# A transformer block on eight cores: the normalization stage rewritten, token rows scattered from where they lie, four expert visits placed among the attention

### What is the reference?

```python
xn  = layernorm(x)                       # [4, 2048, 2048]
q, k, v = xn @ Wq.T, xn @ Wk.T, xn @ Wv.T     # 16 heads of q, 4 of k and v, 128 wide
q, k = elu(rope(q)) + 1, elu(rope(k)) + 1
# causal linear attention: state += k v^T, z += k
attn = (q @ state) / (q @ z + 1e-6)
attn = attn @ Wo.T
probs = softmax(xn @ router_w.T)         # 8 experts, the top 2, weights renormalized
routed = sum over the two: combine * (silu(xn @ w_gate) * (xn @ w_up)) @ w_down   # 1408 wide
shared = sigmoid(xn @ shared_gate_w) * (silu(xn @ sw_gate) * (xn @ sw_up)) @ sw_down  # 5632 wide
out = x + attn + routed + shared
```

### Which lines change?

The normalization runs as a pipeline of ten turns: statistics by `bn_stats`/`bn_aggr` on VectorE, prefix rows normalized to bf16 (`pslot`) and transposed in bf16 into two banks, main rows normalized in place (in `oa`, float32) and transposed through four banks; ScalarE evicts all of the transposes, VectorE casts the transposed main chunk to `XN` with one copy, and the router's matmuls of a chunk come one turn later. The store of `xn_rows` and its loads are gone: the scatter reads `oa` itself (float32 in, bf16 out), and the rope tables of the main rows are loaded behind the scatter of chunk 4. `rk` moves to the middle of the prefix projections. ScalarE evicts `vp`, and rope's rotated copy has two buffers. Of the ring, the first piece kept in U is one that the normalization does not use. `EARLY` goes from 3 to 4; early visits begin one cell sooner; after them `wo` 0 comes before the next visit's `rx`, and its two first row loads come before five of the eight loads of the residual.

```diff
-EARLY = 3
+EARLY = 4
...
-    order = [("pj", n, 0) for n in range(N_PK)] + [("rk", 0, 0)] + [("vp", 0, ct) for ct in range(TCH)]
+    order = [("pj", n, 0) for n in range(N_PK)] + [("vp", 0, ct) for ct in range(TCH)]
+    order.insert(N_PK // 2, ("rk", 0, 0))
...
-        if q == 3:
+        if q == 1:
             cell.append(("sx", 0, 0))
...
-    ahead = 5
+    ahead = 4
...
-    order += [("rx", EARLY, s) for s in range(VSUB[EARLY])]
-    order += [("wo", fq, 0) for fq in range(4)]
+    for fq in range(4):
+        order.append(("wo", fq, 0))
+        if fq == 0:
+            order += [("rx", EARLY, s) for s in range(VSUB[EARLY])]
...
+            def turn_prefix(q):
+                t.wait_ge(s_xnp, q + 1)
+                for hh in range(2):
+                    if q:
+                        t.wait_ge(s_ev_p, 2 * (q - 1) + hh + 1)
+                    bank = PT if hh == 0 else PT2
+                    for k in range(8):
+                        ic = hh * 8 + k
+                        ins = t.transpose(bank[:, k * 128:(k + 1) * 128], pslot(q)[:, ic * 128:(ic + 1) * 128],
+                                          IDB[:, :])
+                    ins.then_inc(s_tpp, 1)
+
+            def turn_main(q):
+                t.wait_ge(s_xnm, q + 1)
+                for r in range(4):
+                    if q:
+                        t.wait_ge(s_ev_a, 4 * (q - 1) + r + 1)
+                    for k in range(4):
+                        ic = 4 * r + k
+                        ins = t.transpose(PS[r][:, k * 128:(k + 1) * 128], oa(q, ic * 128, (ic + 1) * 128), ID32[:, :])
+                    ins.then_inc(s_tpm, 1)
...
+            for q in range(TCH):
+                turn_prefix(q)
+                turn_main(q)
+                if q:
+                    route(q - 1)
+            route(TCH - 1)
...
+            def statistics(q, main):
+                k = 2 * q + main
+                v.wait_ge(s_xm[q] if main else s_xp[q % 3], 16 if main else 16 * (q // 3 + 1))
+                src = oa(q) if main else xslot(q)
+                b0 = main * 24
+                for r in range(4):
+                    v.bn_stats(BNS[:, b0 + 6 * r:b0 + 6 * r + 6], src[:, r * 512:(r + 1) * 512])
+                v.drain()
+                v.bn_aggr(STAT[:, 4 * k:4 * k + 2], BNS[:, b0:b0 + 24]).then_inc(s_var, 1)
...
+            for it in range(TCH + 2):
+                for main in (0, 1):
+                    if it < TCH:
+                        statistics(it, main)
+                    if 1 <= it <= TCH:
+                        normalize(it - 1, main)
+                if it >= 2:
+                    q = it - 2
+                    v.wait_ge(s_ev_a, 4 * q + 4)
+                    v.tensor_copy(lnT(XN, q, 0, ICH), tslot(q)).then_inc(s_ev_v, 1)
...
             def scatter():
-                g.dma_start(cossin("q", 0, NT), d_cos.ap()).then_inc(s_csm, 16)
-                g.dma_start(cossin("q", NT, 2 * NT), d_sin.ap()).then_inc(s_csm, 16)
                 g.wait_ge(s_route, 1)
                 g.wait_ge(s_zero, 16)
-                for ct in range(TCH):
-                    g.wait_ge(s_stg[ct], 16)
+                g.wait_ge(s_xnm, TCH)
+                for ct in (4, 5, 6, 7, 0, 1, 2, 3):
                     for k in range(2):
                         g.indirect_dma_start(
                             d_xg.ap(), bass.IndirectOffsetOnAxis(ap=SLOT[:, 8 * k + ct:8 * k + ct + 1], axis=0),
-                            stage(ct), None).then_inc(s_scat, 16)
+                            oa(ct), None).then_inc(s_scat4 if ct == 4 else s_scat, 16)
+                g.wait_ge(s_scat4, 32)
+                g.dma_start(cossin("q", 0, NT), d_cos.ap()).then_inc(s_csm, 16)
+                g.dma_start(cossin("q", NT, 2 * NT), d_sin.ap()).then_inc(s_csm, 16)
...
-            sy.wait_ge(s_xn, 2 * TCH)
-            for ct in range(TCH):
-                sy.wait_ge(s_xd[ct % 2], 16 * (ct // 2 + 1))
-                sy.dma_start(stage(ct), d_xn[ct * 128:(ct + 1) * 128, :]).then_inc(s_stg[ct], 16)
...
-                    for ct in WO_CT[3:]:
-                        reload_x(ct)
                     sy.wait_ge(s_oev, KVH * TCH)
                     sy.wait_ge(s_sacc, 2 * (2 * TCH - 1))
                     load_x(xs)
                     load_x(xs + 1)
+                    for ct in WO_CT[3:]:
+                        reload_x(ct)
```

More of the change, by code:

```diff
@@ L247, in build_program @@
     d_out = nc.dram_tensor("out", [NT, DM], F32, kind="ExternalOutput")
-    d_xn = nc.dram_tensor("xn_rows", [NT, DM], BF16, kind="Internal")
     d_xg = nc.dram_tensor("x_slots", [NSLOT, DM], BF16, kind="Internal")
@@ L276, in build_program @@
     YSTB = YST.bitcast(BF16)
+    EPS2 = nc.alloc_sbuf_tensor("EPS2", [128, 1], F32)
     GSR = nc.alloc_sbuf_tensor("GSR", [128, 2 * VM], F32)
@@ L283, in build_program @@
     SIG = nc.alloc_sbuf_tensor("SIG", [128, TCH], F32)
-    STAT = nc.alloc_sbuf_tensor("STAT", [128, 16 * 8], F32)
+    STAT = nc.alloc_sbuf_tensor("STAT", [128, 16 * 4], F32)
+    BNS = nc.alloc_sbuf_tensor("BNS", [128, 2 * 24], F32)
     T2 = nc.alloc_sbuf_tensor("T2", [128, 32], F32)
@@ L292, in build_program @@
     PT = nc.alloc_psum_tensor("pt", [128, 1024], BF16)
+    PT2 = PS[6].bitcast(BF16)
     def oa(ct, lo=0, hi=DM):
@@ L299, in xslot, with tslot, pslot, lnT @@
         return WA32[:, (k % 3) * 2048:(k % 3 + 1) * 2048]
-    def uslot(k, lo=0, hi=2048):
+    def tslot(k, lo=0, hi=2048):
         return U[:, (k % 2) * 2048 + lo:(k % 2) * 2048 + hi]
-    def lnT(t, ct, q):
-        return bass.AP(t, (q * 4) * NT + ct * 128, [[t.shape[1], 128], [NT, 4], [1, 128]])
+    def pslot(k):
+        return KV[:, (k % 2) * 2048:(k % 2 + 1) * 2048]
+    def lnT(t, ct, ic, n):
+        return bass.AP(t, ic * NT + ct * 128, [[t.shape[1], 128], [NT, n], [1, 128]])
     A1_32 = A1.bitcast(F32)
@@ L326, in piece @@
         k = n % NRING
-        return WA[:, k * PIECE:k * PIECE + width] if k < 6 else UB[:, (k - 6) * PIECE:(k - 6) * PIECE + width]
+        if k < 6:
+            return WA[:, k * PIECE:k * PIECE + width]
+        u = (4, 0, 1, 2, 3)[k - 6]
+        return UB[:, u * PIECE:u * PIECE + width]
     N_EARLY_X = sum(VSUB[:EARLY])
@@ L334, in xrow @@
         return TRASH[:, :] if n % 2 == 0 else ST[:, 0:2048]
-    def stage(ct):
-        lo = 20480 + 2048 * ct if ct < 6 else 2048 * (ct - 6)
-        return OAB[:, lo:lo + 2048]
     def cossin(kind, lo, hi):
@@ L370, in gbc @@
         return bass.AP(t, col, [[t.shape[1], 128], [1, TCH], [0, NE]])
[L373 to L377, removed]
     def bc(t, col, s1, n1, s2, n2):
@@ L395, in build_program @@
         s_init = sem("state_zeroed")
[L396 to L401, removed]
+        s_var, s_rstd = sem("variances"), sem("rstds")
+        s_xnp, s_xnm = sem("prefix_normalized"), sem("main_normalized")
+        s_tpp, s_tpm = sem("prefix_transposed"), sem("main_transposed")
+        s_ev_p, s_ev_v, s_ev_a = sem("prefix_evicted"), sem("main_evicted_dve"), sem("main_evicted_act")
         s_rmm, s_lg = sem("router_mm"), sem("logits_kept")
@@ L413, in build_program @@
         s_woev, s_sig = sem("wo_added"), sem("gate_sigmoid")
-        s_xd = [sem("xn_rows%d_stored" % i) for i in range(2)]
         s_zt, s_zero = sem("zeros_ready"), sem("x_slots_zeroed")
         s_route, s_rank = sem("slots_ready"), sem("rank_mm")
-        s_stg, s_scat = [sem("xn_staged%d" % i) for i in range(TCH)], sem("xn_scattered")
+        s_scat, s_scat4 = sem("xn_scattered"), sem("xn_scattered4")
         s_piece = [sem("piece%d_loaded" % i) for i in range(NRING)]
@@ L430, in prog_tensor @@
             t.wait_ge(s_c32, 80)
[L431 to L457, removed]
@@ new lines, in turn_main, with route @@
+            def turn_main(q):
[7 more added lines that the diff above has]
+                    ins.then_inc(s_tpm, 1)
+            def route(q):
+                t.wait_ge(s_ev_a, 4 * q + 4)
+                if q:
+                    t.wait_ge(s_lg, q)
@@ L458, in prog_tensor @@
                 for ic in range(ICH):
-                    ins = t.matmul(PS[4][:, 0:NE + 1], uslot(qc + 1, ic * 128, (ic + 1) * 128),
+                    ins = t.matmul(PS[4][:, 0:NE + 1], tslot(q, ic * 128, (ic + 1) * 128),
                                    RT32[:, ic * (NE + 1):(ic + 1) * (NE + 1)], start=(ic == 0), stop=(ic == ICH - 1))
                 ins.then_inc(s_rmm, 1)
+            t.wait_ge(s_cbf, 48)
+            for q in range(TCH):
+                turn_prefix(q)
+                turn_main(q)
+                if q:
+                    route(q - 1)
@@ L471, in banks_free @@
                     t.wait_ge(s_vev, before(n, "vp"))
+                if n == 0:
+                    t.wait_ge(s_ev_v, TCH)
+                    t.wait_ge(s_ev_a, 4 * TCH)
+                    t.wait_ge(s_ev_p, 2 * TCH)
             def project(n, i, p):
@@ L477, in project @@
                     loaded(p)
-                if SCHED[n - 1][0] == "vp":
```

(147 more changed lines are left out.)

### Where does the old version spend its time?

The page is one execution under the profiler, slowest core; times in us unless marked ns, Lnnn a source line. Parts: engine busy times, 40 slices in busy tenths (PEclk is TensorE's granted clock), DMA queues, the critical chain, the costliest instruction groups (busy, mean ns, idle before and its releaser), DMA issues.

```text
span 2726.6 us, 32926 instructions; the slowest of 8 cores (2701.6 to 2726.6 us)
## 1 busy us (share of the span) xinstructions
PE 2382.2 (87%) x12436; PEld 1212.8 (44%) x12436; DVE 584.2 (21%) x1082; ACT 480.2 (18%) x767; POOL 503.5 (18%) x609
## 2 busy tenths in 40 slices
PE   3558859997989929999998999979897989999999
PEld 3554324443444414444544464545544444444444
DVE  3432444322222101110100001111000211044212
ACT  4331224423434400011110101001010000100000
POOL 0001201112212100122222131312222132212000
PEclk9657979999999959999999999999998989999999
DMA  9728935649989883599999999899999999986643
GB/s 280 235 47 172 250 78 89 105 68 177 149 156 147 141 206 55 90 168 186 170 194 169 185 171 183 147 172 167 165 173 169 153 155 168 169 214 177 101 80 119
DMA packets 124360, 422.48 MB, mean 155 GB/s; under 512 B 13872, under 2 KB 14384, under 8 KB 119088
## 3 DMA queue, kind: packets, MB, share of 16 engines
q0 software_dynamic: 87120, 315.23, 70.0%
q1 hardware_dynamic: 26720, 79.98, 9.1%
q10 hardware_dynamic: 10368, 25.17, 3.0%
HBM read 634.86 MB, written 71.30 MB: 259 GB/s over the span
## 4 chain that ended last, share of the span: by engine, by line
PE 76%; DMA 12%; DVE 4%; issue 3%; ACT 2%; DVEq 2%; ACTq 0%; POOL 0%; SPq 0%; POOLq 0%
PE ps L655 22%; PE ps L672 11%; PE ps L636 11%; PE ps L615 8%; PE ps L623 8%; PE ps L586 4%; PE ps L484 4%; DMA WA<-sw_gate_up 3%; PE ps L505 2%; PE ps L459 2%; PE ps L451 1%; DMA TRASH<-x_slots 1%; DMA WA<-sw_down_b 1%; DMA U<-sw_gate_up 1%; PE pt L600 1%
## 5 line engine op out<-in xcount | busy, mean ns | idle before, releaser
L655 PE MATMUL ps<-XN,WA 128*128 128x512 bf16 x1536 | 337.2, 380 | 5.4 <-DMA WA<-sw_gate_up 5.4
L655 PE MATMUL ps<-XN,U 128*128 128x512 bf16 x1280 | 284.6, 383 | 7.9 <-DMA U<-sw_gate_up 6.0
L655 PEld LDWEIGHTS ps<-XN,WA 128*128 128x128 bf16 x1536 | 150.1, 98 | 186.8 <-issue 9.1
L1215 POOL DMA_INDIRECT WA<-w_gate_up,U x131 | 124.3, 949 | 404.2 <-PE ps L655 79.8
L655 PEld LDWEIGHTS ps<-XN,U 128*128 128x128 bf16 x1280 | 125.8, 99 | 160.8 <-issue 15.0
L672 PE MATMUL ps<-WA,A 128*128 128x512 bf16 x792 | 182.1, 387 | 9.5 <-DMA U<-sw_down_b 6.0
L971 DVE TENSOR_TENSOR A<-GS,ps 128x512 bf16<-128x512 f32 x88 | 60.5, 687 | 604.7 <-PE ps L655 604.7
L1215 POOL DMA_INDIRECT U<-w_gate_up,U x111 | 105.5, 950 | 351.4 <-PE ps L655 82.2
L1134 ACT ACTIVATE GS<-ps 128x512 f32<-128x512 f32 x88 | 52.5, 597 | 591.4 <-PE ps L655 591.4
L672 PE MATMUL ps<-U,A 128*128 128x512 bf16 x616 | 143.8, 388 | 12.7 <-DMA WA<-sw_down_b 8.7
L1143 ACT COPY YST<-ps 128x512 f32<-128x512 f32 x128 | 74.9, 586 | 435.3 <-PE ps L636 399.1
(11 more groups left out here) (219 smaller groups left out, 2775.8 us busy)
## 6 DMA issues: line engine op xcount, KB each, us to landing
WA<-sw_gate_up POOLq DMA_DIRECT2D x48, 512.0 KB, 22.8
U<-sw_gate_up POOLq DMA_DIRECT2D x40, 512.0 KB, 20.7
OA<-x_main SPq DMA_DIRECT2D x16, 1024.0 KB, 24.5
x_slots<-YST SPq DMA_DIRECT2D x1, 16384.0 KB, 62.8
y_slots<-YST SPq DMA_DIRECT2D x64, 256.0 KB, 10.2
y_slots<-YST ACTq DMA_DIRECT2D x64, 256.0 KB, 9.8
WA<-sw_down_a POOLq DMA_DIRECT2D x18, 512.0 KB, 19.5
WA<-x_prefix ACTq DMA_DIRECT2D x8, 1024.0 KB, 10.2
```

What stands on the lines that cost most here:

```text
L655: ins = t.matmul(PS[PAIRS[k % 2][half]][:, :], piece(p + half)[:, ic * 128:(ic + 1) * 128], XN[:, ic * NT + tt * 512:ic * NT + tt * 512 + ...
L1215: g.indirect_dma_start(piece(n, width), None, src.ap(), bass.IndirectOffsetOnAxis(ap=U32I[:, col:col + 1], axis=0)).then_inc(s_piece[n % N ...
```

### How fast was the old version?

| what | value |
|---|---|
| time, three runs | 2736.59, 2847.29, 3081.70 us (median 2847.29) |
| profiled execution, own time | 2728.13 us |
| its span (slowest core) | 2726.6 us |
| spans of the eight cores | 2701.6 to 2726.6 us |
| granted TensorE clock, cores | 0.932 to 0.939 |
| TensorE matmul busy | 2382.2 us (87%) |
| VectorE / ScalarE / GpSimd busy | 584.2 / 480.2 / 503.5 us |
| chain that ended last | TensorE 76%, DMA 12%, VectorE 4%, issue 3% |

### What was predicted before the run?

The prediction saw normalization stages waiting on each other with no engine full, and TensorE setting the pace once pipelined. From 2737 us, 60 + 30 + 10 = 100 us less gives 2637 us; predicted 2640, range 2580 to 2705.

### Did it help?

Run time went down by 2.5%.

The changed kernel is faster: ratio 0.9747 of the time before, 95% interval 0.9727 to 0.9768. It took 2663.12 to 2676.10 us, the kernel before about 2737 us. The profiled executions took 2668.49 and 2728.13 us. The spans of the cores are 2644.8 to 2666.9 us after, on average 61 us shorter than before.

The account below looks back on a forecast made before the run.

Parts of the forecast that it names:

- The router done 60 us earlier: Normalization: pipelining removes some 80 us over eight chunk pairs, about 20 return in filling and draining; router done some 60 earlier.
- TensorE sets the pace at about 13 us plus handoffs, 14 to 15 in all: Normalization: with stages overlapped, TensorE limits each chunk pair to 14 to 15 us, against 25.5 us before.
- bf16 halving the prefix set: Normalization: bf16 should halve the prefix set of transposes on TensorE; two sets took about 4 us.
- The value projection 60 us earlier: After the router: row store goes, value-weight load hides behind the projections, so value projection starts about 60 us earlier.
- The scatter reads float32, twice the bytes, but should be done when the first visit wants its rows: Scatter ahead of the first visit: twice the bytes, but done in time; no loss counted in the sum.
- 30 us at the output projection: End of attention: one output-projection block ahead and earlier row loads gain 30 us of TensorE's 35.69 us wait.
- 10 us from the fourth visit: Fourth visit moved among the attention: fills some idle time there, gaining 10 us.
- The rival story: Early visits wait for scatter, fourth visit's weights crowd attention's; 60 to 80 us given back, about 2710 us; within 2%: 0.14.
- an allowance for filling: Normalization: about 20 us of the some 80 us removed come back in filling and draining the deeper pipeline.

### Why was the prediction right, and where its steps failed?

The main cause of the outcome is the pipelined normalization. The router's matmuls end at 162.4 us instead of 222.0 (mean of the cores), and the kernel ends 61.1 us earlier. With the new normalization and its scatter, evictions and rope buffer alone, all else in the old order, the kernel took 0.9753 of the time before, against 0.9747 for the whole change. What the pipeline's overlap, the new statistics and the removed store each bring of the 59.6 us was not parted. The time (2663 to 2676 us) is in the range of 2580 to 2705 us, and some 30 us above the 2640 predicted. By term:

- **The router done 60 us earlier: the size right, the reason wrong.** It came out at 59.6 us. But the step "TensorE sets the pace at about 13 us plus handoffs, 14 to 15 in all" failed. While chunks are being loaded the pace is about 20 us, because ScalarE issues the next prefix load only behind the turn's statistics, so that its 11 to 13 us of transfer stand in the chain; VectorE is idle for up to 7.4 us of them. With the load issued at the turn's start the pace was 13.8 us and the router ended another 20.0 us earlier; the kernel took 0.9671 of the time before. What made up for it is luck: from the first router matmul to the last group's start the pipeline saves 66 us (109.1 us on core 2, against 175.1 us on core 3 before) where the prediction had some 80, and it loses 7.5 us in filling (48.7 against 41.2 us) where the prediction had set 20 aside. The Trainium skill's page "Trainium Kernel Development and Optimization", Best Practices, asks for DMA to overlap compute by double buffering. Three buffers were there in both versions; the runs add that the issue has to come early as well.
- **bf16 halving the prefix set: it did on TensorE (0.88 us for 8 transposes, 3.65 us for 16 in float32), and brought next to nothing.** With those transposes back in float32 the router ended at 162.7 us, 0.3 us later than in the changed kernel and 2.0 us later than in a kernel with bf16 on the same chip.
- **The value projection 60 us earlier: held.** 4.4 us less are lost between the router and projection 8, on top of the 59.6. The store of the rows and its loads, which stood in the chain with 33.98 us, were hidden behind the prefix projections, as the prediction had it.
- **"The scatter reads float32, twice the bytes, but should be done when the first visit wants its rows": priced at nothing, this step failed, with 16.3 us.** The rows were there in time (the last landed at 236.8 us, the visit's first transposes start at 292.07 us, core 2). But the step looked at who reads the rows, not at what stands behind the scatter in GpSimd's queue. The queue took nothing more from 212.87 to 237.23 us, when the last scatter had landed, and the weights of projection 12 landed at 260.3 (core 2). With the scatter alone moved from ahead of projection 12 to behind projection 15 nothing was lost there (-0.3 against 16.0 us), and the kernel took 0.9702. The page "Perfetto Trace Analysis" of the Trainium skill, section "Per-instruction lifecycle", says of DMAs issued from GpSimd that the profiled interval covers the writing of descriptors and not the movement of data, and that the descriptor buffer may fill. The trace agrees with the first: an instruction of 0.95 us, and 4.6 to 24.8 us to the landing. It is consistent with the second, which no run here isolates.
- **30 us at the output projection: 20 to 24.** The loss there fell from 52.8 to 28.9 us, and with the order put back alone it was 48.9 us. What stays is the residual's load, 40.72 us in the chain, which VectorE waits for before it evicts the slot rows. The prediction counted the TensorE work that fills the wait and not that the output projection's first block needs this load itself.
- **10 us from the fourth visit: none.** The loss behind the start of the output projection's second block did not fall (99.9 to 102.3 us), and with the visit put back the kernel took 0.9633 of the time before. It is no gain; whether it costs up to 8 us stays open.
- **Not in the sum: 8.1 us more lost among the attention.** This is in the main the standing queue once more. With the scatter moved behind projection 15, 79.8 us were lost there, against 84.8 us on the same chip with the scatter in its new place. With the normalization alone, where the scatter stands behind projection 15 too but goes out 10 us later (204.35 against 194.89 us, core 2), 85.2 us were lost, and 7.9 of the 8.0 us more than before lie ahead of projection 16, whose weights were asked for behind the standing queue.

Counted by stretch: 60 + 30 + 10 = 100 us were predicted and 61 came (mean of the cores; by the ratio of the slowest cores it is 2.5% of 2737, 69 us). 16 went to the weights behind the scatter, 8 among the attention (some 5 of them the scatter's too), 6 at the output projection, 12 at the fourth visit and behind; 4 were gained in the first projections. The rival story, early visits waiting for the scatter and for crowded weights, named the right transfer but the wrong one waiting for it: a projection's weights, not the visit.

### What carries over to other kernels?

In a pipeline look at when each load is issued and not only at how many buffers it has: an issue that stands behind computation in the issuing engine's program can put the whole transfer into every turn's chain, here 13 of 20 us. A burst of sixteen indirect transfers held back whatever the same queue was to ask for next by 24 us here, so put the loads that are needed soonest ahead of it. And check a correct total by its terms: here a pace that was wrong and an allowance for filling that was wrong cancelled by luck.

### What did the hardware show that was not expected?

- GpSimd's queue took 14 or 16 scatters of 128 rows, then nothing until those in flight had landed, in the kernel before (10.84 us) and after (24.36 us), though by the landings no semaphore that the program waits for was missing. Scatters land one every 2.5 us from float32 rows and one every 1.0 to 1.7 us from bf16 rows of the same width in elements (issued about 1.2 us apart in both).
- Float32 transposes took the same at either level of TensorE's clock. In the kernel before, 8 of them took 1.95 us at a granted clock of 1.00 (start 34.51 us; 2.4 GHz) and 1.94 us at 0.50 (start 155.27 us; 1.2 GHz), and 32 router matmuls 6.98 us in both. So the low clock of the normalization cost these float32 instructions nothing; in the bf16 projections that follow it the first 16 matmuls took 6.0 us, against 3.47 us at full clock.

```profile
34.51 1.95 PE ps L451 x8
41.41 6.98 PE ps L459 x32
...
155.27 1.94 PE ps L451 x8
...
167.70 6.98 PE ps L459 x32
```

The windows of the same kernel that give the clock (the third number from the end):

```profile
25.00:50.00 25.00, 14.96 (x64) 13.02 (x64) 8.91 (x16) 12.01 (x18) 0.54 (x1) 1.00 0.87 283
...
150.00:175.00 25.00, 14.96 (x64) 13.02 (x64) 10.00 (x22) 10.23 (x16) 1.59 (x3) 0.50 0.00 0
```
